# Moving the softmax shift into the last projections, spilling the values by head, and reordering the first attention loads

### What is the reference?

```python
# per sequence: S = 4096 tokens, D = 1024, H = 16 heads of HD = 64
x = x + layernorm(attn(layernorm(x)))
x = x + layernorm(ffn(layernorm(x)))     # routed experts, two iterations, then a refining pair of matrices

def attn(x):
    q, k, v = split_heads(x @ qkv_w.T + qkv_b)
    scores = (q @ k.T) / 8
    out = softmax(scores) @ v
    return merge_heads(out) @ proj_w.T + proj_b
```

### Which lines change?

The square root of the queries' lengths, the sigmoid and the root of the keys' greatest length are taken inside chunks 4, 5 and 7 of the projections in place of after them; the two roots are multiplied where the product had been under one root. The values' spill is laid out by head, so that a head is one run of 4,160 bytes in each partition in place of 32 runs of 130 bytes, and the spill writes runs of 520 bytes. SyncE issues the first two heads' loads without waiting for the rows of ones, which TensorE now waits for, and GpSimd issues the feed-forward's weight loads once 24 groups of scores are done.

```diff
--- before.py
+++ after.py
@@ -46,7 +46,7 @@
 
     s_qt = spill("s_qt", [8, 128, TOK], BF16)
     s_kt = spill("s_kt", [8, 128, S], BF16)
-    s_v = spill("s_v", [128, 32, 1040], BF16)
+    s_v = spill("s_v", [16, 128, 2080], BF16)
     s_fw1 = spill("s_fw1", [16, 128, D], BF16)
     s_fw2 = spill("s_fw2", [16, 128, D], BF16)
     s_x2 = spill("s_x2", [TOK, D], F32)
@@ -128,7 +128,7 @@
     XnTv = XnT.rearrange("p (b c n) -> p b c n", b=2, c=8)
     Kstv = Kst.rearrange("p (b j n) -> p b j n", b=2, j=8)
     Qstv = Qst.rearrange("p (j n) -> p j n", j=8)
-    Vstv = Vst.rearrange("p (b a h c) -> p b a h c", b=2, a=4, h=16)
+    Vstv = Vst.rearrange("p (b h a c) -> p b a h c", b=2, h=16, a=4)
     mvv = mv.rearrange("p (i k) -> p i k", k=2)
 
 
@@ -329,8 +329,9 @@
                 e.dma_start(out=s_qt[:, :, tok].rearrange("j p n -> p j n"), in_=Qstv) \
                     .then_inc(sem["d_qs"], 16)
             e.wait_ge(sem["v_e"], 16 * c + 16)
-            e.dma_start(out=s_v[:, 4 * c:4 * c + 4, :], in_=Vst[:, (c & 1) * 4160:(c & 1) * 4160 + 4160]
-                        .rearrange("p (a n) -> p a n", a=4)).then_inc(sem["d_vs%d" % (c & 1)], 16)
+            e.dma_start(out=s_v[:, :, 260 * c:260 * (c + 1)].rearrange("h p n -> p h n"),
+                        in_=Vst[:, (c & 1) * 4160:(c & 1) * 4160 + 4160].rearrange("p (h n) -> p h n", h=16)) \
+                .then_inc(sem["d_vs%d" % (c & 1)], 16)
         for b in range(2):
             e.wait_ge(sem["d_ks%d" % b], 64)
             e.wait_ge(sem["d_vs%d" % b], 64)
@@ -490,12 +491,17 @@
                 if c < 4 and i == 18:
                     v.wait_ge(sem["t_sel"], sq_first(c) + 16)
                     v.tensor_copy(nq2[0:16, c * 512:(c + 1) * 512], pf[0:16, 2560:3072]).then_inc(sem["v_nq"], 1)
-        v.drain()
-        v.reduce_max(km[0:16, 8:9], km[0:16, 0:8], axis=AX.X).then_inc(sem["v_kmx"], 1)
-        v.wait_ge(sem["a_c8"], 1)
-        v.tensor_scalar(C8[64:80, :], nq2[0:16, :], -1.0, 480.0, ALU.mult, ALU.add)
-        v.wait_ge(sem["a_c8"], 2)
-        v.tensor_scalar(swpp[:, 1:2], swpp[:, 0:1], -1.0, 1.0, ALU.mult, ALU.add)
+                if c == 6 and i == 12:
+                    v.wait_ge(sem["a_c8"], 2)
+                    v.tensor_scalar(swpp[:, 1:2], swpp[:, 0:1], -1.0, 1.0, ALU.mult, ALU.add)
+                if c == 7 and i == 11:
+                    v.drain()
+                    v.reduce_max(km[0:16, 8:9], km[0:16, 0:8], axis=AX.X).then_inc(sem["v_kmx"], 1)
+                if c == 7 and i == 13:
+                    v.wait_ge(sem["a_c8"], 3)
+                    v.tensor_scalar(km[0:16, 8:9], km[0:16, 8:9], -1.0, None, ALU.mult)
+                    v.drain()
+                    v.tensor_scalar(C8[64:80, :], nq2[0:16, :], km[0:16, 8:9], 480.0, ALU.mult, ALU.add)
 
     def pre_scalar(a):
         def rstd(c):
@@ -523,6 +529,11 @@
             if n >= 4:
                 a.wait_ge(sem["t_sel"], n - 3)
             return a.activation(out=sqt[:, (n % 4) * 512:(n % 4 + 1) * 512], in_=src, func=AF.Square, bias=bias)
+
+        def root(x):
+            a.activation(out=x, in_=x, func=AF.Ln, bias=eps_pp[0:16, 0:1])
+            a.drain()
+            a.activation(out=x, in_=x, func=AF.Exp, scale=0.5).then_inc(sem["a_c8"], 1)
 
         a.wait_ge(sem["v_const"], 1)
         rstd(0)
@@ -547,12 +558,16 @@
                     rstd(c + 1)
                 if c < 7 and 6 <= i < 10:
                     norm(c + 1, i - 6)
-        a.wait_ge(sem["v_kmx"], 1)
-        a.activation(out=nq2[0:16, :], in_=nq2[0:16, :], func=AF.Ln, scale=km[0:16, 8:9], bias=eps_pp[0:16, 0:1])
-        a.drain()
-        a.activation(out=nq2[0:16, :], in_=nq2[0:16, :], func=AF.Exp, scale=0.5).then_inc(sem["a_c8"], 1)
-        a.wait_ge(sem["d_fbias"], 96)
-        a.activation(out=swpp[:, 0:1], in_=swt_pp, func=AF.Sigmoid).then_inc(sem["a_c8"], 1)
+
+                if c == 4 and i == 12:
+                    a.wait_ge(sem["v_nq"], 4)
+                    root(nq2[0:16, :])
+                if c == 5 and i == 12:
+                    a.wait_ge(sem["d_fbias"], 96)
+                    a.activation(out=swpp[:, 0:1], in_=swt_pp, func=AF.Sigmoid).then_inc(sem["a_c8"], 1)
+                if c == 7 and i == 12:
+                    a.wait_ge(sem["v_kmx"], 1)
+                    root(km[0:16, 8:9])
 
     with nc.Block() as block:
         block.sync(pre_sync)
@@ -583,11 +598,9 @@
         e.dma_start(out=QTa[bi][64:65, :], in_=C8[64 + h:65 + h, :]).then_inc(sem["d_Q%d" % bi], 16)
         if h >= 2:
             e.wait_ge(sem["t_av"], groups_to(128 * (h - 1)))
-        e.dma_start(out=Vb[bi].rearrange("p (a c) -> p a c", c=65), in_=s_v[:, :, h * 65:(h + 1) * 65],
-                    allow_slow_non_contiguous=True).then_inc(sem["d_V%d" % bi], 16)
+        e.dma_start(out=Vb[bi], in_=s_v[h]).then_inc(sem["d_V%d" % bi], 16)
 
     def att_sync(e):
-        e.wait_ge(sem["v_kone"], 1)
         load_head(e, 0)
         load_head(e, 1)
         e.dma_start(out=iwbc, in_=iw.unsqueeze(0).broadcast_to([128, D]),
@@ -617,6 +630,8 @@
         g.memset(CWv[0:64, 5, :], 0.0)
         g.drain().then_inc(sem["g_zero"], 1)
         g.wait_ge(sem["g_zero"], 1)
+
+        g.wait_ge(sem["t_qk"], 24)
         g.dma_start(out=rb2_r[0:1, :], in_=rb2.unsqueeze(0)).then_inc(sem["d_wt"], 16)
         g.dma_start(out=hb2_r[0:1, 0:1], in_=hb2.unsqueeze(0)).then_inc(sem["d_wt"], 16)
         g.dma_start(out=rw2b.rearrange("p (c n) -> p c n", c=2),
@@ -665,6 +680,8 @@
                 h, q0, kt = u // 128, (u // 64) % 2 * 1024 + u % 2 * 512, u // 2 % 32
                 bi, use = h & 1, h // 2 + 1
                 if u % 128 == 0:
+                    if h < 2:
+                        t.wait_ge(sem["v_kone"], h + 1)
                     t.wait_ge(sem["d_K%d" % bi], 16 * use)
                     t.wait_ge(sem["d_Q%d" % bi], 32 * use)
                 mm = t.matmul(bank(u % 6), KTa[bi][0:65, kt * 128:(kt + 1) * 128],
@@ -726,6 +743,7 @@
 
     def att_vector(v):
         v.memset(KTa[0][64:65, :], 1.0)
+        v.drain().then_inc(sem["v_kone"], 1)
         v.memset(KTa[1][64:65, :], 1.0)
         v.drain().then_inc(sem["v_kone"], 1)
         for n in range(32):
```

### What did one profiled run look like?

The page is one execution under the profiler, slowest core; times in us unless marked ns, Lnnn a source line. Parts: engine busy times, 40 slices in busy tenths (PEclk is TensorE's granted clock), DMA queues, the critical chain, the costliest instruction groups (busy, mean ns, idle before and its releaser), DMA issues. The chain is left out here.

```text
span 2513.3 us, 35625 instructions; the slowest of 8 cores (2498.6 to 2513.3 us)
## 1 busy us (share of the span) xinstructions
PE 2184.1 (87%) x11344; PEld 1048.9 (42%) x11344; DVE 1044.2 (42%) x1445; ACT 1635.9 (65%) x1829; POOL 245.3 (10%) x316
## 2 busy tenths in 40 slices
PE   4999993699999999999999885778888898989875
PEld 2434441244444444444444332444536363645533
DVE  5433552010000100100001384586776869695871
ACT  1344222599999999999999544555565656555542
POOL 1200003110000000000000130000111111011112
PEclk9999996799999999999999997889999898989887
DMA  9962416932222223221220272022535444353546
GB/s 180 152 130 87 135 66 110 130 80 60 56 55 56 55 56 54 41 34 31 30 31 9 85 255 88 9 85 90 170 102 168 158 137 144 116 190 104 176 151 201
DMA packets 239891, 255.64 MB, mean 102 GB/s; under 512 B 145425, under 2 KB 159761, under 8 KB 237666
## 3 DMA queue, kind: packets, MB, share of 16 engines
q1 hardware_dynamic: 191522, 216.15, 31.5%
q0 software_dynamic: 48192, 37.21, 9.4%
HBM read 227.14 MB, written 50.59 MB: 111 GB/s over the span
## 5 line engine op out<-in xcount | busy, mean ns | idle before, releaser
L719 ACT ACTIVATE Ab<-pf 128x1536 bf16<-128x1536 f32 (+1 forms) x683 | 922.8, 1524 | 56.7 <-PE pf L670 36.1
L670 PE MATMUL pf<-QTa,KTa 65*128 65x512 bf16 x2048 | 556.8, 380 | 42.7 <-DMA QTa<-C 29.8
L687 PE MATMUL pf<-Ab,Vb 128*65 128x512 bf16 x2048 | 555.4, 380 | 41.6 <-DMA Vb<-s_v 30.7
L687 PEld LDWEIGHTS pf<-Ab,Vb 128*65 128x65 bf16 x2048 | 225.5, 111 | 275.0 <-issue 56.2
L1216 ACT ACTIVATE T<-pf 128x512 f32<-128x512 f32 x480 | 260.2, 603 | 105.5 <-PE pf L1049 45.0
L740 DVE COPY Osb<-pf 65x1024 f32<-65x1024 f32 x32 | 39.1, 1221 | 649.7 <-PE pf L687 649.7
L670 PEld LDWEIGHTS pf<-QTa,KTa 65*128 65x128 bf16 x2048 | 159.7, 96 | 352.9 <-issue 262.3
L393 PE MATMUL pf<-XnT,wT 128*128 128x512 bf16 x768 | 181.4, 382 | 2.0 <-DVE wT L443 1.1
L1112 PE MATMUL pf<-ring,hrT 128*128 128x512 bf16 x512 | 142.1, 405 | 35.1 <-DMA ring<-s_fw 34.3
L1044 PE MATMUL pf<-CW,HL 128*128 128x512 bf16 x480 | 148.0, 421 | 24.2 <-ACT T L1216 23.5
L525 ACT ACTIVATE sqt<-Kst 128x512 bf16<-128x512 bf16 x64 | 40.3, 630 | 171.2 <-DVE Kst L468 170.9
(11 more groups left out here) (223 smaller groups left out, 2537.0 us busy)
## 6 DMA issues: line engine op xcount, KB each, us to landing
ring<-s_fw SPq DMA_DIRECT2D x384, 256.0 KB, 4.3
xt<-xb SPq DMA_DIRECT2D x32, 512.0 KB, 10.3
s_v<-Vst SPq DMA_DIRECT2D x8, 1040.0 KB, 6.6
Vb<-s_v SPq DMA_DIRECT2D x16, 520.0 KB, 10.4
s_kt<-Kst SPq DMA_DIRECT2D x8, 1024.0 KB, 5.0
KTa<-s_kt SPq DMA_DIRECT2D x16, 512.0 KB, 6.7
rb<-s_rc SPq DMA_DIRECT2D x32, 256.0 KB, 3.9
f2f<-fw SPq DMA_DIRECT2D x16, 512.0 KB, 7.4
```

Source lines behind the costliest of these rows:

```text
L670: mm = t.matmul(bank(u % 6), KTa[bi][0:65, kt * 128:(kt + 1) * 128], QTa[bi][0:65, q0:q0 + 512], start=True, stop=True)
L687: mm = t.matmul(bank(6 + hf)[0:65, :], Vbv[:, kt, :], Abuf[n % 4][:, u % 3 * 512:u % 3 * 512 + 512], start=kt == 0, stop=kt == 31)
L719: a.activation(out=Abuf[n % 4][:, 0:w], in_=bank(3 * (n % 2), 3)[:, 0:w], func=AF.Exp, scale=0.125) \
```

### How long did it take before?

| what | value |
|---|---|
| time before, lowest and highest run | 2512.79 us, 2689.2 us |
| the profiled execution's own time | 2514.85 us |
| its span | 2513.3 us (cores 2498.6 to 2513.3) |
| busy: TensorE, ScalarE, VectorE | 87%, 65%, 42% |
| 390 to 464 us: TensorE busy, granted clock, DMA share | 11.77 of 74.00 us, 0.54, 0.94 |
| 464 to 600 us: TensorE busy, ScalarE busy, DMA share | 133.24, 129.73 of 136.00 us, 0.59 |
| 600 to 1560 us: TensorE busy, ScalarE busy, DMA share | 901.31, 856.04 of 960.00 us, 0.28 |
| exponential of a group in attention (L719) | 683 of them, mean 1524 ns |
| loads of a head, issue to landing, median of all heads: keys, values | 6.7 us, 10.4 us |
| the same for the values of the first two heads | 35.7 us |
| TensorE idle in front of its matmuls with values (L687), released by the values' load | 30.7 us, one time |

### What happened to the run time?

Run time stayed within half a per cent, down by 0.26%.

The changed kernel took 2510.01 us (median of 30 runs) where the kernel before took 2518.05 us (median of 29 runs). The ratio over the undisturbed runs of both is 0.9974, with a 95% interval of 0.9965 to 0.9982: some 6.5 us faster, a small gain clear of the noise. Some runs of both kernels were slower at a lower granted clock; they are in the medians and not in the ratio. The profiled execution took 2506.94 us, with spans of 2489.1 to 2505.4 us over the cores.

A forecast was written before the change was run, and what follows sets the result against it. The prediction took TensorE to be bound by waiting where the change acts. About 46 us won at attention's start less about 28 us of stall gave some 18 us, to 2496 us, range 2466 to 2511.

The forecast's parts named there:

- the start of attention: At the block boundary: the steady run of attention starts near 414 us, not 460.28, taking away about 46 us.
- The side: Whole kernel: faster, by some 18 us to 2496 us; chance 0.90 of landing within 2%.
- the chain of the stall: In early attention: late weights delay GpSimd's first scaled row, SyncE waits, the second division and third copy come late.
- The cause given for the early start: At attention's start: with the weights out of the way, keys and queries land by about 410 us, values by 412.
- the two terms: Around attention's start: about 46 us taken away by the earlier start, about 28 us given back by the stall.
- The stall: In early attention: the third copy waits for the second half head's division, near 535 us; about 28 us.
- The sum: Whole kernel: 46 less 28, some 18 us, to 2496 us.
- the wait for the ones: At attention's start: without it SyncE issues the first loads near 402 us in place of 408.59.
- That taking the shift earlier would not shorten the block: At the block's end: the last values' spill must still land, so the block ends near 401 us all the same.
- a little: At the block's end: the last values' spill, laid out by head, lands a little later; block end near 401 us.
- That no wait in steady attention hangs on how the values are loaded: In steady attention: values loaded in longer runs take DMA time off, but no wait hangs on it.
- The stronger gain that I had named: Early attention: GpSimd's issue ends by 490 us, nothing given back, loads land quicker: 2460 us; over 2% faster, chance 0.08.

### Why was the prediction right or wrong?

The prediction was 2496 us, range 2466 to 2511: a gain of 46 us at the start of attention, 28 us of it given back by a stall, 18 us in sum. The measured time was 2510.01 us, and the gain some 6.5 us (ratio 0.9974). The side and the chain of the stall were right. The cause given for the early start was not the one that was needed. The step that failed is the sizing of the two terms: the gain was forecast some 6 us too large and the stall some 5 us too small, and the net, a difference of two large terms, came out almost three times too large.

**The main cause of the measured outcome.** Attention starts 40 us sooner and then loses 33 us. SyncE waits, in the order of its program, for the first row of the second feed-forward matrix that GpSimd scales, and that row stands behind weight loads that the change starts 45 us later in the mean over the cores (448.3 in place of 403.3 us). With nothing altered but the place of that wait in SyncE's order, the kernel took 0.9835 of the time before instead of 0.9974, and of 32.9 us lost 0.7 were left. With the weights started at once it took 0.9826, and with the weights started after 8 groups of scores instead of 24 it took 0.9879, with the stall shrunk from 32.9 to 11.8 us.

**The start of attention.** I said that TensorE's first matmul with the values would come near 414 us, 46 us sooner than on the slowest core before (460.28). In the mean over the cores it went from 458.5 to 418.3 us, a gain of 40.2 (on the slowest cores 43.1). This term was sized 6 us too large, in three parts. I said that SyncE would issue the first load near 402 us, and it was 404.4 in the mean. I gave 12 us from that load to the matmul, and it took 14.0. And I had set out from a core that began 1.8 us later than the mean.

The late first load is the spill by head. On the slowest core the next block began 9.87 us after the last spill's issue; with the old layout and the weights at once it was 4.87 us, and in the kernel before 6.38 us. So the earlier shift by itself shortened the block by some 2 us, and the new layout of the spill made it 5 us longer.

**The stall.** I said that GpSimd would end its issue at 510 to 515 us, that the second half head's division would come near 535 us, and that VectorE's third copy of a finished half head would wait 28 us. The issue ended at 516.5 us, but then a piece of the matrix had to be loaded beside the weights and scaled, and SyncE waits for that too before it turns to the second division. This took 12.3 us from the load's issue to the store's (518.81 to 531.13), where the same step had taken 6.9 us in the kernel before (509.05 to 515.98). The division's multiplication came at 542.25 us, and the third copy at 543.57. Forecast were 28 us, and 32.9 us were lost in the mean over the cores.

**The sum.** 40.2 less 32.9 leaves 7.3 us, and 6.5 us were measured. By the two terms of the prediction it was 18. An error of 6 us in one and 5 in the other is small beside 40 and beside 33, and large beside what is left of them. That the time still lay inside the stated range, by 1 us, is no merit of the two terms.

**The cause of the early start.** The prediction put it down to the weights being out of the way. That was not needed: with the weights started at once the matmul came at 417.7 us in the mean, against 418.3. Nor was the new layout needed: with the old layout and the weights at once it came at 411.7 us. What those two kernels keep is the earlier shift and SyncE's loads without waiting for the rows of ones, so that the first head's loads are issued 3.4 us ahead of GpSimd's instead of 5.4 us behind. In the last of them the first head's values, in short runs but ahead of the weights, landed in 8.4 us, and the second head's, issued 10.8 us later behind them, in 52.5.

Order is not the only way to it. With the wait for the ones put back, the weights at once and the new layout, the matmul came at 433.1 us: the way from the first load took 20.0 us, against 49.8 in the kernel before with short runs, and 14.5 with the loads ahead. Of the order and the long runs each is enough for most of the 36 us that this way became shorter, and the changed kernel has both, with the late weights besides. Whether late weights alone would have done it is not shown. The prediction counted the wait for the ones as 6 us of issue; with short runs its place in the line of loads was worth far more.

The Trainium skill, in "DMA: Bandwidth & Descriptors", section "Queues, rings and completion order", says that each DMA engine takes turns between the queues that have work for it, a packet at a time. From this I infer that, of two queues with work at once, the one whose transfer is cut into many small pieces comes forward slowest. The runs agree: behind the weights the first two heads' values took 35.7 us to land in short runs (median of the two) and 14.0 us in long ones. The turns themselves are not seen in any run here.

**The other claims.** That taking the shift earlier would not shorten the block, because of the last spill, held in its outcome: the shift was ready at 391.87 us and the next block's first load came at 403.87. But the spill by head landed more than "a little" later. The next block began at 399.82 us in the kernel before; I forecast it near 401 us, and it was 403.87. That no wait in steady attention hangs on how the values are loaded held too: with the old layout put back the kernel was no slower, at 0.9946 against 0.9974. The stronger gain that I had named, GpSimd's issue ending by 490 us with nothing given back, did not come with the late weights. With the weights at once and all else as changed it nearly did: the first scaled row came at 485.55 us, 2.4 us were lost, and the ratio was 0.9826, still short of the 2460 us that I had named.

### What carries over to other kernels?

When a change starts one stream of loads later, follow every semaphore that its last item signals: a queue that runs several chains in one order of program stalls all of them at the first such wait, however far the chain itself is from being urgent. Before holding back a large stream to protect a small one, try to issue the small one first; here, with short runs, the first value matmul came 14.4 us after the first head's first load where the loads stood 3.4 us ahead of the weights, and 49.8 us after it where they stood 5.4 us behind. Holding the weights back cost some 30 us. A forecast that is the difference of two large terms deserves a range as wide as the errors of both.

### What did the runs show of the hardware?

A spill of 1,040 KB in runs of 520 bytes held the block open for 9.87 us after its issue (394.00 to 403.87), where the same bytes in runs of 8,320 bytes took 4.87 us (393.41 to 398.28, with the old layout and the weights at once). Over all eight spills, the changed kernel against the one before, the median from issue to landing rose from 6.6 to 15.6 us, and that of the token tiles loaded beside them from 10.3 to 16.1 us; the projections hid it, except for the last spill:

```profile
xt<-xb SPq DMA_DIRECT2D x32, 512.0 KB, 16.1
s_v<-Vst SPq DMA_DIRECT2D x8, 1040.0 KB, 15.6
Vb<-s_v SPq DMA_DIRECT2D x16, 520.0 KB, 7.5
```

In every kernel GpSimd's issue stopped after the tenth of 16 expert weight loads, for 39 to 59 us, and went on once the DMA engines had almost run dry (their busy share in the last microsecond of the pause was 0.02 in the kernel before and 0.01 in the changed one). So a program whose order puts anything urgent behind such loads waits for the transfers, though it never asked for them. In the kernel before this pause was 58.86 us, in the changed one 40.18 us.
